# Eight-core graph stack: twelve state transposes issued as DMA, adjacency also loaded transposed, second attention's mask and maximum in one operation

**Profiler page.** How to read it: one execution, slowest core, us unless ns; L and a number is a source line. 1 busy time by engine, 2 the same in 40 slices (tenths; PEclk the granted TensorE clock), 3 DMA queues, 4 the chain that set the end, 5 groups by cost and what they waited for, 6 DMA issues and landing times.

```text
span 245.6 us, 5690 instructions; the slowest of 8 cores (242.2 to 245.6 us)
## 1 busy us (share of the span) xinstructions
PE 233.1 (95%) x1689; PEld 158.4 (64%) x1689; DVE 216.5 (88%) x734; ACT 202.5 (82%) x546; POOL 129.3 (53%) x149
## 2 busy tenths in 40 slices
PE   7997878999999999999999999999999999999993
PEld 2684346885879697797698685565465555645581
DVE  2368999999999999899997889799979899788995
ACT  4457999999999999999996786989869776966870
POOL 5139399578699888753736557262111502063063
PEclk9979999999999999999999999999999999999999
DMA  5885000000000000000000000000000000000014
GB/s 147 213 212 151 3 0 3 1 1 4 0 4 0 0 5 0 0 3 1 4 0 3 0 1 3 0 3 1 0 3 1 3 0 0 3 0 1 3 43 129
DMA packets 9951, 5.82 MB, mean 24 GB/s; under 512 B 321, under 2 KB 9793, under 8 KB 9922
## 3 DMA queue, kind: packets, MB, share of 16 engines
q1 hardware_dynamic: 7794, 4.42, 7.0%
q10 hardware_dynamic: 2128, 1.05, 1.4%
HBM read 4.42 MB, written 1.05 MB: 22 GB/s over the span
## 4 chain that ended last, share of the span: by engine, by line
PE 74%; DVE 11%; ACT 4%; SPq 3%; DMA 3%; issue 3%; DVEq 1%; POOL 0%; ACTq 0%
PE banks L512 14%; PE banks L514 14%; PE banks L513 14%; PE banks L657 12%; PE banks L646 5%; PE banks L765 3%; DMA xw<-in_x 3%; PE banks L752 3%; DVE logit L1329 2%; PE banks L625 2%; SPq L479 2%; PE banks L699 2%; PE banks L710 1%; DVE xw L1513 1%; DVE k_rows L1292 1%
## 5 line engine op out<-in xcount | busy, mean ns | idle before, releaser
L920 ACT ACTIVATE prob<-prob,negmax 128x128 f32<-128x128 f32 x128 | 49.5, 399 | 0.1
L1135 POOL TENSOR_TENSOR prob<-prob,rowinv 128x512 f32<-128x512 f32 x30 | 34.0, 1152 | 10.2 <-DVE rowinv L1353 10.0
L657 PE MATMUL banks<-u_t,probT 128*128 128x128 f32 x256 | 31.3, 277 | 0.0
L657 PEld LDWEIGHTS banks<-u_t,probT 128*128 128x128 f32 x256 | 30.1, 192 | 1.2 <-DVE probT L1359 0.2
L1329 DVE CUSTOM_DVE_ANT_0 logit<-banks,l_mask_t 128x128 f32<-128x128 f32 x128 | 28.0, 285 | 0.6 <-PE banks L625 0.6
L1183 POOL TENSOR_TENSOR hs_lo<-hs,hs_hi 128x512 f16<-128x512 f32 x10 | 12.5, 1253 | 29.9 <-DVE hs_hi L1507 12.0
L920 ACT ACTIVATION_READ_ACCUMULATOR prob<-prob,negmax 128x1 f32 x128 | 25.4, 198 | 0.0
L512 PE MATMUL banks<-agg_hi_t,wih_hi 128*128 128x512 f16 (+1 forms) x63 | 23.2, 369 | 0.4 <-DVE agg_lo_t L1446 0.4
L512 PE MATMUL banks<-hs_hi,whh_hi 128*128 128x512 f16 (+1 forms) x63 | 23.2, 369 | 0.1
L514 PE MATMUL banks<-agg_hi_t,wih_lo 128*128 128x512 f16 (+1 forms) x63 | 23.2, 369 | 0.0
L514 PE MATMUL banks<-hs_hi,whh_lo 128*128 128x512 f16 (+1 forms) x63 | 23.2, 369 | 0.0
(11 more groups left out here) (215 smaller groups left out, 675.8 us busy)
## 6 DMA issues: line engine op xcount, KB each, us to landing
xw<-in_x SPq DMA_DIRECT2D x4, 256.0 KB, 7.8
adj_in<-in_adj SPq DMA_DIRECT2D x4, 256.0 KB, 7.5
out<-xw ACTq DMA_DIRECT2D x3, 256.0 KB, 2.4
weight_sb<-in_weight SPq DMA_DIRECT2D x1, 589.5 KB, 8.0
fc_sb<-in_fc SPq DMA_DIRECT2D x2, 256.0 KB, 6.8
fc_sb<-in_fc SPq DMA_DIRECT2D x1, 512.0 KB, 8.4
gru_sb<-in_gru SPq DMA_DIRECT2D x1, 512.0 KB, 9.2
out<-xw ACTq DMA_DIRECT2D x2, 128.0 KB, 2.3
```

Source lines behind the costliest of these rows:

```text
L657: last = mm(bank_of(st)[:, 0:D], probT[:, b % RPT, cols(h)], u_t[:, b % RU, cols(h)], start=(h == 0), stop=(h == HEADS - 1))
L920: a.activation(prob[:, b % RP, cols(h)], prob[:, b % RP, cols(h)], ACT.Exp, scale=sign, bias=negmax[:, b % RP, h:h + 1], accum_out=rowsum[ ...
L1135: p.tensor_tensor(four(prob[:, b % RP, c]), four(prob[:, b % RP, c]), rowinv[:, b % RP, 4 * half:4 * half + 4].unsqueeze(2) .broadcast_to( ...
```

**Timings so far.**

| | before |
|---|---|
| time, median of 3 runs | 246.6 us (245.42 to 248.21) |
| span of the profiled execution, slowest core | 245.6 us |
| spans of the 8 cores | 242.2 to 245.6 us |
| TensorE (PE) busy | 233.1 us, 95% |
| VectorE (DVE) busy | 216.5 us, 88% |
| ScalarE (ACT) busy | 202.5 us, 82% |
| GpSimd (POOL) busy | 129.3 us, 53% |
| chain that ended last | PE 74%, DVE 11%, ACT 4% |

**Computes.**

```python
# x: (128 graphs, 128 nodes, 128 features) f32; adj: (128, 128, 128) of 0 and 1
h = relu(layernorm(x)); x = x + L0(h, adj)    # 8-head attention, sigmoid
h = relu(layernorm(x)); x = x + L1(h, adj)    # one-head attention
h = relu(layernorm(x)); x = x + L2(h, adj)    # (1 + eps) h + adj @ h, two-layer perceptron
h = relu(layernorm(x)); x = x + L3(h, adj, mask)

def L1(x, adj, W, a):
    h = x @ W
    e = (h @ a[:d])[:, :, None] + (h @ a[d:])[:, None, :]
    e = where(e >= 0, e, 0.2 * e)
    return softmax(where(adj > 0, e, -9e15), axis=2) @ h

def L3(x, adj, mask, weight, w_ih, w_hh, b_ih, b_hh):
    h = x
    for l in range(5):
        agg = einsum("bij,bid->bjd", adj != 0, h @ weight[l])
        gi, gh = agg @ w_ih.T + b_ih, h @ w_hh.T + b_hh
        r = sigmoid(i_r + h_r); z = sigmoid(i_z + h_z); n = tanh(i_n + r * h_n)
        h = (1 - z) * n + z * h
    return h * mask
```

**Modification.** Steps `T` of the recurrent steps 1, 3, 4 and 7 to 15 leave TensorE and ScalarE. The sync engine issues two transposing DMAs for each, one for the high and one for the low part, from SBUF to `nat`, which now has three slots; four `T` steps (16 to 19) stay as they were. The host hands the adjacency over transposed as well, and one more DMA of 1 MB loads it; the sixteen transposes of `ADJ` are gone, and the addition works in place, for three groups on GpSimd and for one on VectorE. In the second attention one operation for each graph adds the mask and takes the maximum; the leaky slope is applied to the maximum alone on VectorE, and to the whole tile by ScalarE in a new step `L1`. From recurrent step 6 on, the new state is z h - (z - 1) n: the product z h is made as soon as z is there. All the engines' lists are new orders (cut here to their heads), and six steps of warm-up matmuls, 33 in all, stand in place of four with 25.

```diff
-RN, RA, RR, RB, RZ, RD = 2, 2, 3, 2, 2, 3
+RN, RA, RR, RB, RZ, RD = 3, 2, 3, 2, 2, 3
-GRU_LATER = [s for s, (layer, _) in enumerate(GRU_STEPS) if layer > 0]
+MOVED = (1, 3, 4, 7, 8, 9, 10, 11, 12, 13, 14, 15)
+KEPT = [s for s, (layer, _) in enumerate(GRU_STEPS) if layer > 0 and s not in MOVED]
-WARM_UP = (12,5,4,4)
+WARM_UP = (12, 5, 4, 4, 4, 4)
...
     "tensor": """
-        PH:0@0 PH:1@1 PH:2@0 PQ:0@2 HT:0,0@1 PB@0 PQ:1 PG:0@3 PG:1@4 KQ:0@2 PO@5 U:0@4,2 S:0@0,1 HT:0,1@3 PS@4 S:1@6,7 PW:0@2
+        PH:0@2 PB@6 PH:1@2 PH:2@4 PH:3@3 PQ:0@5 PH:4@4 HT:0,0@7 PQ:1 PG:0@3 KQ:0@1 PG:1@6 PO@3 S:0@0,1 HT:0,1@4 PS@2 U:0@3,5
...
+    "sync": """
+        T:1 T:3 T:4 T:7 T:8 T:9 T:10 T:11 T:12 T:13 T:14 T:15
     """,
...
+                sp.dma_start(adj_self[:, :, :].rearrange("p g (b j) -> p (g b) j", b=GB), adj_t.rearrange("b d n -> d b n"))\
+                    .then_inc(adj_t_loaded.sem, 16)
+
+                for st in sync_order:
+                    s = st[1]
+                    l, g = GRU_STEPS[s]
+                    if s >= RN:
+                        sp.wait_ge(*agg_ready.at(s - RN))
+                    for part, src, made in ((0, hs_hi, h_hi), (1, hs_lo, h_lo)):
+                        sp.wait_ge(*made.at(GRU_AT[l - 1, g]))
+                        sp.dma_start_transpose(four(nat[:, s % RN, part * W4:(part + 1) * W4]), src[:, g, :])\
+                            .then_inc(nat_moved[s % RN].sem, 16)
...
-                    elif kind == "ADJ":
...
-                        for b in range(GB):
-                            last = nc.tensor.transpose(bank_of(st)[:, cols(b)], adj_in[:, g, cols(b)], ident)
-                        last.then_inc(adjT_ready.sem, 1)
...
+                    elif kind == "L1":
+                        g = st[1]
+                        act.wait_ge(*e_masked.at(g))
+                        a.activation(e1_t[:, :], e1_t[:, :], ACT.Prelu, scale=-1.0, alpha=0.2).then_inc(e_leaky.sem, 1)
...
-                        v.tensor_tensor(t, bank_of(st)[:, :], l1_mask[:, g, :], ALU.add).then_inc(e_masked.sem, 1)
+                        for b in range(GB):
+                            last = v.tensor_tensor_reduce(t[:, cols(b)], bank_of(st)[:, cols(b)], l1_mask[:, g, cols(b)],
+                                                          -1.0, 3e38, ALU.add, ALU.min, negmax1[:, b:b + 1])
+                        last.then_inc(e_masked.sem, 1)
+                    elif kind == "M1":
+                        g = st[1]
                         dve.wait_ge(*e_masked.at(g))
-                        v.scalar_tensor_tensor(t, t, 0.2, t, ALU.mult, ALU.max).then_inc(e_leaky.sem, 1)
-                        dve.wait_ge(*e_leaky.at(g))
-                        v.tensor_reduce(negmax1[:, :], four(t), AX.X, ALU.max, negate=True).then_inc(e_negmax.sem, 1)
+                        v.scalar_tensor_tensor(negmax1[:, :], negmax1[:, :], 0.2, negmax1[:, :], ALU.mult, ALU.min)\
+                            .then_inc(e_negmax.sem, 1)
...
-                            v.tensor_tensor(t, t, z_t[:, s % RZ, part_of(s)], ALU.mult).then_inc(zdiff.sem("vector"), 1)
+                            dve.wait_ge(*n_gate.at(s))
+                            v.scalar_tensor_tensor(n, z_t[:, s % RZ, part_of(s)], 1.0, n, ALU.subtract, ALU.mult)\
+                                .then_inc(zdiff.sem, 1)
```

More of the change, by code:

```diff
@@ L117 @@
[L117 to L121, removed]
@@ new lines @@
+        PW:3@0 PT:1@4,6 O:0@5 PT:2@4,6 O:1@1 S:5@4,5 U:4@0,3 PT:3@6,2 S:6@4,5 O:2@0 O:3@7 S:7@5,6 U:5@4,7 PT:4@0,3 S:8@4,5
+        U:6@6,2 O:4@1 PT:5@7,0 PW:4@6 HT:1,0@5 S:9@3,4 U:7@7,2 HT:0,3@0 D1:0@5 O:5@3 V1:0@7 S:10@1,2 PT:6@4,0 KQ:3@5 O:6@0
+        PT1:0@1 PT:7@6,0 S:11@2,3 U:8@4,1 O1:0@6 O:7@5 PT:8@2,6 U:9@7,4 U:10@3,6 S:12@1,2 O:8@5 PT:9@4,3 U:11@2,1 PT:10@7,0
+        S:13@4,5 O:9@3 U:12@7,4 S:14@5,6 Z:0@2 O:10@1 PT:11@7,0 U:13@4,7 O:11@5 H:0@3,2 U:14@0,6 PT:12@7,5 HT:1,1@3 Y:0@6
+        S:15@2,3 D1:1@1 V1:1@4 U:15@6,5 O:12@7 PT:13@3,1 HT:1,2@2 PT1:1@4 HT3:0@0 O:13@7 AG:0@3 O1:1@6 D1:2@4 GR:0@3 GH:0@4
@@ new lines @@
+        GI:0@7 V1:2@6 PT:14@2,0 GU:0@1 PT1:2@2 O:14@0 O1:2@3 PT:15@4,6 Z:1@7 O:15@2 H:1@0,5 GH:1@2 AG:1@3 Y:1@4 GR:1@1 GU:1@7
+        HT:1,3@2 Z:2@5 GI:1@1 D1:3@3 H:2@2,0 V1:3@1 HT3:1@0 Y:2@7 AG:2@6 PT1:3@5 O1:3@2 GR:2@5 GH:2@7 AG:3@3 GH:3@2 GI:2@0
+        GU:2@7 GU:3@5 Z:3@4 GR:3@3 H:3@7,2 HT3:2@5 GI:3@0 Y:3@4 GH:4@6 AG:4@3 GH:5@5 AG:5@1 GR:4@4 GI:4@3 GR:5@6 HT3:3@5
+        GU:4@4 GI:5@1 AG:6@3 GU:5@6 GR:6@2 GH:6@7 AG:7@5 GU:6@4 GI:6@3 GR:7@0 GU:7@6 GH:7@1 AG:8@3 GI:7@0 GH:8@4 GR:8@5 GI:8@3
@@ new lines @@
+        GU:8@2 AG:9@6 GH:9@1 GH:10@2 GR:9@3 AG:10@5 GI:9@6 GU:9@0 GU:10@3 GR:10@0 AG:11@1 GI:10@4 GH:11@0 GR:11@6 GU:11@1
+        GI:11@7 AG:12@3 GH:12@1 GH:13@6 GR:12@5 AG:13@7 GI:12@4 GU:12@2 GU:13@7 GI:13@5 GH:14@2 AG:14@3 GR:13@1 GR:14@4 T:16@3
+        GI:14@1 GU:14@6 AG:15@7 GH:15@0 AG:16@3 GR:15@5 GI:15@6 GU:15@7 GH:16@5 GR:16@2 T:17@4 GI:16@6 GU:16@7 AG:17@4 XT:0@6
+        GH:17@2 T:18@0 GR:17@3 GI:17@1 GU:17@4 AG:18@0 GH:18@2 T:19@3 GR:18@1 GU:18@5 AG:19@1 GI:18@6 AG:20@2 XT:1@3 GR:19@0
@@ L130 @@
+        GU:19@5 GH:19@4 GR:20@1 GI:19@0 GH:20@6 GI:20@4 GU:20@7 XT:2@4 XT:3@1 XT:4@0
     """,
     "scalar": """
[L132 to L135, removed]
@@ L141 @@
[L141 to L144, removed]
+        PX PF LA:0,0 PB HT:0,0 PQ PG:0 KQ:0 PG:1 LA:0,1 PO PL:0 PL:1 PL:2 HT:0,1 PS U:0,0 LK:0 E:0 PW:0 KQ:1 U:1,1 LA:0,2 PW:1
@@ new lines @@
+        LK:2 E:1 HT:0,2 E:2 LK:3 PW:2 KQ:2 PT:1,1 PW:3 E:3 PT:2,1 E:4 LK:5 U:3,1 E:5 X1:0 U:5,0 LK:6 PT:4,0 E:6 LA:0,3 PT:5,0
+        LK:8 HT:1,0 E:7 HT:0,3 E:8 L1:0 PW:4 E1:0 KQ:3 V1:0 LK:9 PT1:0 E:9 LK:10 U:8,1 E:10 U:10,0 U:10,1 LK:11 X1:1 E:11
+        PT:10,0 LA:2,0 U:11,0 LK:13 PT:10,1 U:12,0 E:12 Z:0 E:13 X1:2 H:0 U:14,1 LK:14 HT:1,1 PT:12,1 E:14 PT:12,0 V1:1 L1:1
+        E1:1 U:14,0 PT:13,1 N:0 HT:1,2 HT3:0 U:15,0 PT1:1 I:0 AG:0 E:15 L1:2 GR:0 GH:0 E1:2 PT:14,0 PT:14,1 V1:2 GN:0 PT1:2
@@ new lines @@
+        GU:0 LA:2,1 PT:15,0 PT:15,1 Z:1 X1:3 H:1 AG:1 LA:2,2 GH:1 GR:1 HT:1,3 Z:2 GU:1 GN:1 H:2 L1:3 N:1 E1:3 HT3:1 V1:3 I:1
+        PT1:3 AG:2 GH:2 GR:2 AG:3 GH:3 LA:2,3 GN:2 GU:2 Z:3 GU:3 N:2 HI:2 H:3 GR:3 HT3:2 I:2 GN:3 AG:4 AG:5 GH:4 GR:4 GH:5 N:3
+        HI:3 HT3:3 GR:5 I:3 GN:4 GU:4 AG:6 GN:5 GU:5 GR:6 AG:7 GU:6 GN:6 GR:7 GU:7 HI:4 AG:8 GN:7 GR:8 GU:8 AG:9 GN:8 GR:9
+        AG:10 GU:9 GN:9 GU:10 HI:7 GR:10 AG:11 GN:10 GR:11 GU:11 AG:12 GN:11 GR:12 AG:13 GU:12 GN:12 HI:10 AG:14 GU:13 GR:13
@@ new lines @@
+        GR:14 GN:13 T:16 AG:15 GU:14 GN:14 GR:15 AG:16 HI:14 GN:15 GU:15 GR:16 T:17 AG:17 GU:16 GN:16 T:18 GR:17 GU:17 AG:18
+        XT:0 GN:17 T:19 GR:18 AG:19 GU:18 AG:20 GN:18 GR:19 GU:19 GR:20 GN:19 XT:1 GU:20 GN:20 XT:2 XT:3 XT:4
+    """,
+    "vector": """
+        PK:0 LN:0,0 PK:1 AE:0 AM:0 HT:0,0 PQ LN:0,1 PG:0 KQ:0 LN:0,2 PG:1 PE S:0 HT:0,1 PS SM:0 S:1 S:2 U:0,1 E:0 LK:1 U:1,0
+        U:2,1 PW:0 SM:1 S:3 PT:0,0 SM:2 KQ:1 PT:0,1 PW:1 HT:0,2 E:1 U:2,0 S:4 LN:0,3 PR E:2 PW:2 PT:1,0 SM:3 KQ:2 O:0 PW:3
+        PT:2,0 LK:4 SM:4 E:3 U:3,0 S:5 U:4,0 PT:3,0 SM:5 E:4 PT:3,1 U:4,1 S:6 O:1 SM:6 O:2 O:3 S:7 E:5 X1:0 PT:4,1 LN:1,0
+        U:5,1 U:6,0 SM:7 S:8 U:6,1 LK:7 PT:5,1 HT:1,0 S:9 SM:8 E:6 U:7,0 U:7,1 D1:0 O:4 M1:0 E:7 HT:0,3 O:5 PT:6,0 E:8 PT:6,1
+        S:10 PW:4 SM:9 O:6 SM:10 KQ:3 E1:0 PT:7,0 S:11 PT:7,1 O1:0 AE:1 E:9 U:8,0 O:7 PT:8,0 PT:8,1 LN:2,0 U:9,0 U:9,1 E:10
+        SM:11 S:12 PT:9,0 O:8 PT:9,1 X1:1 U:11,1 SM:12 S:13 LK:12 E:11 SM:13 LN:1,1 U:12,1 S:14 PT:11,0 SM:14 E:12 PT:11,1 O:9
+        O:10 Z:0 U:13,1 O:11 U:13,0 NM:12,1 X1:2 E:13 LN:1,2 HT:1,1 AE:2 AL:1 Y:0 LN:3,0 D1:1 M1:1 S:15 LA:3,0 PT:13,0 SM:15
+        O:12 E:14 ADJ:2 N:0 HT:1,2 LK:15 O:13 E1:1 U:15,1 AG:0 D1:2 O1:1 E:15 M1:2 LN:2,1 GM:0 GI:0 E1:2 ZD:0 O:14 HW:0 HI:0
+        O1:2 Z:1 O:15 LN:2,2 X1:3 LN:1,3 AG:1 LA:1,3 Y:1 LN:3,1 HT:1,3 GM:1 Z:2 GI:1 D1:3 M1:3 ZD:1 HW:1 N:1 HI:1 E1:3 Y:2
+        LN:3,2 AG:2 O1:3 LN:2,3 GM:2 AG:3 GI:2 LA:3,2 AE:3 DF:2 ZD:2 Z:3 HW:2 N:2 GM:3 GI:3 Y:3 LN:3,3 AG:4 ZD:3 AG:5 LA:3,3
+        HW:3 GM:4 N:3 GI:4 GM:5 GI:5 DF:4 AG:6 DF:5 ZD:4 ZD:5 HW:5 HI:5 GM:6 AG:7 GI:6 HW:4 ZD:6 HW:6 HI:6 GM:7 AG:8 GI:7 GM:8
+        ZD:7 GI:8 AG:9 ZD:8 HW:8 HI:8 GM:9 AG:10 GI:9 DF:9 ZD:9 HW:9 HI:9 GM:10 AG:11 GI:10 ZD:10 GM:11 GI:11 AG:12 ZD:11
+        HW:11 HI:11 AG:13 GM:12 GI:12 DF:12 ZD:12 HW:12 HI:12 AG:14 LO:10 GM:13 GI:13 GM:14 ZD:13 GI:14 AG:15 DF:14 ZD:14
+        HW:14 GM:15 GI:15 AG:16 LO:14 DF:15 ZD:15 GM:16 GI:16 HI:15 LO:15 AG:17 XT:0 ZD:16 HW:16 HI:16 GM:17 GI:17 AG:18 ZD:17
+        GM:18 AG:19 GI:18 XT:1 AG:20 ZD:18 GM:19 GI:19 GM:20 GI:20 ZD:19 HW:19 DF:20 ZD:20 XT:2 XT:3 XT:4
@@ new lines @@
+        PC LN:0,0 LN:0,1 KB:0,0 KB:0,1 LN:0,2 AM:1 XB:0 NM:0,1 NM:0,0 XB:1 KB:1,0 KB:1,1 ADJ:0 PL:0 NM:1,0 NM:1,1 NM:2,0
+        NM:2,1 AM:2 NM:3,0 NM:3,1 LN:0,3 KB:2,0 NM:4,0 NM:4,1 KB:2,1 AL:0 NM:5,0 NM:5,1 LN:1,0 LA:1,0 PL:1 AL:2 NM:6,1 NM:6,0
+        NM:7,0 NM:8,0 NM:7,1 AM:3 XB:2 NM:8,1 KB:3,0 KB:3,1 XL:0 NM:9,1 NM:9,0 NM:10,0 PL:2 NM:10,1 LN:2,0 NM:11,0 NM:11,1
```

(95 more changed lines are left out.)

62 lines of the change are left out of this document (10 added, 52 removed).

**Estimate beforehand.** TensorE was taken to bound the kernel from about 40 us to the last matmuls. Savings of 5.4 us (state transposes), 1.2 us (adjacency) and 0.4 us (end) sum to 7.0 us: 246.6 to 239.6 us, range 235 to 247 us.

**After the run.** New time over old: 0.9897, so faster.

The changed kernel takes 244.5 us, median of four runs (243.9 to 244.8), against 246.6 us before: a ratio of 0.9897, with a 95% interval of 0.9854 to 0.9940. That is 2.1 us by the medians and 2.5 us by the ratio, where 7.0 us were forecast.

The account below looks back on a forecast made before the run.

Parts of the forecast that it names:

- the twelve moved transposes: Recurrent stage: eight state transposes hold TensorE 0.45 us, twelve steps lose them, so 5.4 us come off the end.
- The latency of the DMAs: Recurrent stage: landing in three to five us, against about 2 us for transposes and copy, expected to be mostly hidden.
- three steps: Recurrent steps 1, 3 and 4, the only ones where the DMAs' latency was not expected to be hidden.
- The price of a pair: Recurrent stage: two transposing DMAs done in three to five us, from a plain 128 KB one landing in 2.3 us.
- The adjacency's transposes: Before the recurrent stage: sixteen transposes cost TensorE 1.9 us; 1.2 us counted, as the other engines are full there too.
- The term that the forecast put at nothing: Attention stage, other operations: no cost counted; ScalarE losing twelve copies and getting four passes back "only makes room".
- The end of the kernel: Behind the last tanh: the state update is one operation shorter, about 0.4 us saved.
- The strongest way to the other side: Recurrent stage: 24 transposing DMAs run one behind another; about 285 us at 5 us each, 249 at 3.5; chance 0.2.

**Why the prediction was wrong.**

The kernel became faster, as forecast, but by 2.5 us and not by 7.0: 244.5 us against a forecast of 239.6 us.

- **The main cause: TensorE's time freed in the recurrent stage didn't come off the end.** The forecast read "TensorE busy 20.00 of 20 us" as "TensorE alone sets the pace", and took the twelve moved transposes, 5.4 us, off the end. This step failed. With just these transposes taken off TensorE in the kernel before, its lists of steps kept, and with no wait for the state (the DMAs read a constant tile), the kernel took 0.9970 of before's time (0.9936 to 1.0004), 0.7 us less and not 5.4. Its recurrent stage, from the first to the last product with the edges, went from 119.4 to 117.7 us, 1.7 us less, and TensorE's idle time in it rose from 1.5 to 3.5 us. What stood right behind TensorE is read from the trace and not tested: VectorE was busy for 19.65 of 20 us from 160 to 180 us, and the chain of waits went there over VectorE and GpSimd, through one step's gates. The forecast had it that the two other engines have room, but in one of its two recurrent stretches VectorE had 19.55 of 20 us: the row for it was there and was not weighed.
- **The latency of the DMAs was under-rated, and the new lists made up for it.** The forecast had it hidden by the interleaving of the groups, but for three steps. In the old interleaving it isn't: the moved transposes alone made the kernel 3.5% slower (254.3 to 257.9 us), and nine of the twelve products waited for the landing on core 3. Against the 0.9970 without these waits, the landing cost 3.8%, or 9 us. The price of a pair, "three to five" us, was about right: 3.7 us by the medians, 1.2 us of issue for each and 2.5 us to land, and 5.35 us at the worst one read. The error was in thinking that the old order left room for it. The new lists leave more: the landing costs them 1.5 us, since the changed kernel with no wait for the state took 0.9836 against 0.9897. The Trainium skill, "DMA: Bandwidth & Descriptors", section "Rules for kernel authors", says to issue a DMA early, to compute meanwhile and to wait late. The runs agree: the landing cost 9 us in the order that wasn't made for it and 1.5 us in the new one.
- **The adjacency's transposes were sized about rightly, but the head of the kernel gave no net gain.** The forecast counted 1.2 of their 1.9 us, since ScalarE and VectorE are full there as well. Put back on TensorE in the changed kernel, they made the recurrent stage begin 1.2 us later in the median of the cores, and the kernel 2.3 us slower in all. But the change as a whole began that stage at 114.9 us against 115.1 us on core 3, and at 114.6 against 113.1 us in the median of the eight cores. The term that the forecast put at nothing is the cost of the change's other operations in the attention stage. With all of them in the old lists of steps the recurrent stage began at 115.5 to 118.4 us, and with the old ones there, the transposes of the state alone moved and no wait for the state, at 112.1 to 115.3 us. TensorE's idle time between 40 and 115 us comes with them in either order: 0.05 us before, 3.2 to 3.6 us in the old order, 4.05 us in the new. Which of these operations costs it stays open. With three of GpSimd's steps given to VectorE the kernel took 0.9871, the same, which clears GpSimd only if VectorE had the room.
- **The end of the kernel** was forecast to be 0.4 us shorter by the update's missing operation. From the last product to the end of the span it is 11.1 us against 11.0 us before (core 3: 243.0 - 231.9 and 245.5 - 234.5), so nothing came of it.
- **The strongest way to the other side** was to be a queue of DMAs that run one behind another. Their issue takes 24 times 1.2 us, 29 us in a stage of 117 us, and no lasting queue built up. Only where two pairs followed each other at once, at 182 us, did a landing take 4.1 us and the next issue 2.3 us. It was latency and not rate that could have made the kernel slower, and without the new lists it did.

The sum as measured, by core 3 of both profiles: 0.2 us from the head, 2.4 us from the recurrent stage (119.4 to 117.0 us between products), nothing from the tail, 2.5 us of span (245.5 to 243.0). The stage's part is itself a sum of three, by the runs' medians: 1.6 us from the freed TensorE (119.3 to 117.7 us), 1.9 us from the new order and the shorter update together (to 115.8 us), which the forecast had no term for, and 1.1 us lost again to the landing (to 116.9 us). So that the direction came out right is owed to the new order as much as to the removed work.

**What to carry to other kernels.**

An engine that is busy for 20.00 of 20 us is not alone in setting the pace when a neighbour stands at 19.5: here 5.4 us of work taken from the first shortened its stage by 1.7 us. Where work moves from an engine to a DMA, count a landing for each hand-over (2.5 us here, and up to 4.4), and move the steps' order with it; the same twelve DMAs made this kernel 3.5% slower in the old order and serve a faster one in the new. A helper engine that the chain of waits names is a suspect and no more: giving its work to another engine is a cheap test, but one that only a gain decides if the other engine is full.

**What the runs showed of the hardware.**

The landing of a transposing DMA of a 128 x 512 f16 tile, issued by the sync engine, varied from 2.4 to 4.5 us in the kernel with the transposes alone moved and to 5.9 us in the changed kernel with no wait for the state, with a median of 2.4 or 2.5 us on every core read. A kernel that waits for it spreads out over the cores: with the transposes alone moved, the cores of one execution took 246.4 to 256.7 us and those of the others 245.7 to 255.9 us, with the wait left out as well 241.0 to 244.0 us, and in the changed kernel 241.0 to 243.0 us. On the slowest core of the first the granted clock, too, was 0.91 from 180 to 200 us, a stretch in which TensorE was busy for 16.75 of 20 us.

From 10 to 20 us the granted clock differed with the head of the lists, the steps ahead of the recurrent stage. With the new head, which has 29 warm-up matmuls in its first 12 us, it was 1.00 on all 40 cores of five profiled executions. With the old head, that of the kernel before, which has 21, it was below 1.00 (0.66 or 0.83) on 30 of the 40 cores of five others, the kernel before among them, with 1.00 on core 3 and 0.83 on core 0. The heads also differ in their order, so that the number of warm-up matmuls isn't shown to be the reason. In the kernel before it made no visible difference to the start of the recurrent stage: 111.9 to 115.1 us on the cores at 1.00, 112.6 to 115.3 us on those at 0.83.
